# A graph network's dense branch directly behind its test, and its node table stored ahead of the keys and in two halves

## The chip, the core and the metric

The kernel runs on one core of a Trainium2 chip. The metric is the device time of one execution in microseconds (us), as the median of several runs. Five engines work side by side, each with its own stream of instructions: TensorE (PE in the profile: matmuls; PEld: its weight loads), VectorE (DVE), ScalarE (ACT), GpSimd (POOL) and SyncE (SP). They wait for each other through semaphores. DMA transfers are issued from the streams of SyncE, ScalarE and GpSimd.

## The reference, cut to what matters

There are 6250 nodes with 64 features and 200000 edges sorted by their target node. A first layer weighs each edge's message by a coefficient of its type; a second layer is two mean aggregations.

```python
h = jnp.maximum(_layernorm(x, axis=-1), 0.0)
# first layer: E edges, 32 types, 4 bases
coeff = w_comp[etype]
msg_b = jnp.einsum('ei,bio->ebo', h[src], weight)
msg = jnp.einsum('ebo,eb->eo', msg_b, coeff) * edge_norm[:, None]
x = x + jax.nn.relu(jax.ops.segment_sum(msg, dst, num_segments=N) + bias)
h = jnp.maximum(_layernorm(x, axis=-1), 0.0)
# second layer: twice mean-aggregate, with a relu between
mean = segment_sum(h[src], dst) / jnp.maximum(cnt, 1.0)[:, None]
h1 = jax.nn.relu(mean @ W1_l + b1 + h @ W1_r)
mean = segment_sum(h1[src], dst) / jnp.maximum(cnt, 1.0)[:, None]
x = x + mean @ W2_l + b2 + h1 @ W2_r
```

## The kernel before

**Set-up.** The edges' targets and sources are loaded by rows of 128. VectorE computes two things from them and from x: the *keys* (L1025, L1027; a pair of numbers for each edge, stored to DRAM by SyncE at L508) and the *node table* (the layer-normed, relu'd x: sums of squares L1033, ScalarE's square root L756, the scaled relu L1039; stored to DRAM as `tables[0]` from ScalarE's queue in two transfers, L762 for 48 rows of each partition and L764 for the 106 rows left). ScalarE counts with seven `Sign` activations (L767, `tile_cnt`), one for each of the `WC = 7` columns of thresholds, how many edge tiles lie below each of 784 windows' first targets. VectorE turns the counts into integers (L1055, L1056). GpSimd then waits for the table (L667, a semaphore value of 32: two transfers) and begins to gather node rows by an indirect DMA for each tile of 128 edges (L675, four to a group, eight groups with buffers of their own). After `KEYS_AFTER = 2` groups it gathers seven times from the stored keys (L690, with `tile_cnt_i` as indices), and from these VectorE finds each window's first edge (L1107 to L1119), which is what the main loop's key loads need.

**Main loop.** 49 steps of eight groups. For each group VectorE builds one-hot and weighted one-hot matrices (L1238, L1250, L1327, L1146), TensorE multiplies the gathered rows with them (L1613) and builds an edge-count matrix in windows (L1596), and ScalarE evicts it (L866, L869) and copies the next group's row indices (L744). A group's buffer is free for GpSimd when its matmul is done and its indices are copied.

**The end.** VectorE counts faults (cases that the fast path can't hold) and writes `fault_i`; each engine loads that value and branches. With no fault, the second layer runs as dense matmuls with the edge-count matrix: on TensorE `sage_dense` (L1780 sums times weights, L1791 transposes, L1801 times `W2_r`, L1771 the large matmuls of 512 columns), on VectorE `dense` (`hidden` L1500 to L1513, `output` L1529 and L1533). With a fault, `general` repeats the gather and loop twice. In the text of VectorE's and TensorE's streams `general` stands first:

```python
with dve.If(fault > 0):
    general()
with dve.Else():
    dense()
```

The inputs here have no fault. VectorE's last work ahead of the branch is the additions of L1275, and TensorE's is two small batches of L1780.

Of the kernel before, what the change touches and what calls it, by code (L numbers as in the profile page):

```python
# [6 lines left out]
def gnn_kernel(nc, x, src, dst, etype, weight_e, w_basis, w_comp, bias,  # L7
# [22 lines left out]
    ALU, ACT, AX = mybir.AluOpType, mybir.ActivationFunctionType, mybir.AxisListType.X  # L30

    P = 128
# [16 lines left out]
    TALL = BLK * P  # L49
# [4 lines left out]
    PAD_TILES = [max(0, min(TPG, GROUPS * TPG - (U - 1 - u) * TPG - -(-E // SUB))) for u in range(U)]  # L54
    XN = N // P
    XREST = N - XN * P
    KEYS_AFTER = 2
    XH = (XN + 2) // 2
    ST = U * TPG
    PAD = 1_000_000  # L60
# [47 lines left out]
    with ExitStack() as ctx:  # L108
# [3 lines left out]
        def sem(name):  # L112
            return ctx.enter_context(nc.semaphore(name))
# [215 lines left out]
        var_ready = sem("var_ready")  # L329
        std_ready = sem("std_ready")  # L330
        table_rows_ready = sem("table_rows_ready")
        table_stored = sem("table_stored")

        idx_ready = sem("idx_ready")
# [303 lines left out]
        def _(pool):  # L638
# [25 lines left out]
            pool.memset(faults[:, :], 0.0).then_inc(pool_consts, 1)  # L664
            pool.memset(acc[:, 1, :], 0.0).then_inc(pool_consts, 1)

            pool.wait_ge(table_stored, 32)  # L667
            pool.wait_ge(tiles_stored, 32)

            def gather_group(k, ready, it, u, tiles=TPG):  # L670
# [32 lines left out]
            fault = pool.value_load(fault_i[0:1, 0:1], min_val=0, max_val=1)  # L703
            with pool.If(fault > 0):
                for k in (1, 2):
                    pool.wait_ge(table_stored, 32 * k + 32)
                    gathers(k, idx_ready_sage)
            pool.nop()

# [1 line left out]
        def _(act):  # L711
# [44 lines left out]
            act.activation(stat[:, 3, 0:NBLK], stat[:, 2, 0:NBLK], ACT.Sqrt).then_inc(std_ready, 1)  # L756
            act.wait_ge(thr_ready, 1)
            act.wait_ge(tile_high_back, 16)
            for c in range(WC):
                if c == 3:  # L760
                    act.wait_ge(table_rows_ready, 1)
                    act.dma_start(tables[0][0:P * XN, :].rearrange("(p j) d -> p j d", p=P),  # L762
                                  xc[:, 0:XN, :]).then_inc(table_stored, 16)
                    act.dma_start(tables[0][P * XN:N, :], xc[0:XREST, XN, :]).then_inc(table_stored, 16)  # L764
                if c:
                    act.wait_ge(tile_signs, c)
                act.activation(scratch, tile_high, ACT.Sign, bias=thr[:, 2, c:c + 1], scale=-1.0,  # L767
                               accum_out=tile_cnt[:, c:c + 1]).then_inc(tile_signs, 1)
# [180 lines left out]
        def _(dve):  # L949
# [67 lines left out]
            for js in halves:  # L1017
# [4 lines left out]
            tr = ps[0:BLK, 6, 0:3 * P].rearrange("b (k n) -> b k n", k=3)  # L1022
            link(dve.tensor_copy(tiles_t[:, :, :], tr[:, 0:2, :]))
            dve.nop().then_inc(tiles_ready, 1)
            dve.scalar_tensor_tensor(out=keys_all[:, :, :, 0], in0=dst_rows_f, scalar=float(NBLK), in1=blk_of,  # L1025
                                     op0=ALU.mult, op1=ALU.add)
            link(dve.scalar_tensor_tensor(out=keys_all[:, :, :, 1], in0=blk_of, scalar=-float(P), in1=src_rows_f,  # L1027
                                          op0=ALU.mult, op1=ALU.add))
            dve.nop().then_inc(keys_ready, 1)

            for h, js in enumerate(halves):
                dve.wait_ge(squared, h + 1)
# [3 lines left out]
            link(dve.reciprocal(st[:, 1, :], st[:, 3, :]))  # L1036
            scale = st[:, 1, :].unsqueeze(2).to_broadcast([P, NBLK, D])
            dve.wait_ge(mid_ready, 2)
            link(dve.scalar_tensor_tensor(out=xc[:, 0:NBLK, :], in0=norm_mid, scalar=0.0, in1=scale,  # L1039
                                          op0=ALU.max, op1=ALU.mult))  # L1040
            dve.nop().then_inc(table_rows_ready, 1)

            by_group = tr.rearrange("b k (g t) -> b k g t", t=TPG)
            dve.tensor_reduce(low_high_t[:, 0, :], by_group[:, 0, :, :], axis=AX, op=ALU.min)
# [6 lines left out]
            link(dve.tensor_copy(meta_t[:, :, :], low_high_t[:, :, :]))  # L1051
            dve.nop().then_inc(meta_ready, 1)

            dve.wait_ge(tile_signs, WC)
            link(dve.tensor_scalar(tile_cnt[:, :], tile_cnt[:, :], 0.5, TALL / 2, ALU.mult, ALU.add))  # L1055
            link(dve.tensor_copy(tile_cnt_i[:, :], tile_cnt[:, :]))  # L1056
            dve.nop().then_inc(tile_cnt_ready, 1)

# [59 lines left out]
            link(dve.tensor_scalar(lens, lens, float(P * WVIS), None, ALU.is_gt, ALU.add, accum_out=faults[32:33, 3:4]))  # L1118
            link(dve.tensor_scalar(faults[32:33, 4:5], starts[:, NW - 1:NW], float(E - P * WVIS), None, ALU.is_lt))  # L1119
            dve.wait_ge(keys_stored, 16)  # L1120
            dve.wait_ge(table_stored, 32)
            dve.wait_ge(parts_ready, 1)
            dve.wait_ge(s_consts, CONST_DMAS)

# [410 lines left out]
            def dense():  # L1535

                dve.memset(parts2[:, :, HID:HID + 1], 1.0).then_inc(parts2_ready, 1)
                link = chain(chunk_step)
                for e, (blk0, w) in enumerate(UNITS):
                    hidden(e, blk0, w, link)  # L1540
                add_root(len(UNITS) - 1, link)
                dve.wait_ge(nodes_done, len(UNITS))
                for f in range(FULLC + 1):
                    output(f, f * 4, min(4, NBLK - f * 4))
# [1 line left out]

            aggregate(0)
            fault = last_blocks()
            with dve.If(fault > 0):
                general()  # L1550
            with dve.Else():
                dense()
            dve.nop()

        @block.tensor
        def _(pe):
# [204 lines left out]
            def dense(f, blocks, lo, hi):  # L1761

                buf, bank, halves = f % NBUF, f % NBUF if f < FULLC else NBUF, CH if f < FULLC else RESTH
                if lo == 0:
                    pe.wait_ge(a_loaded[buf], 16 * (f // NBUF + 1))
                    if f >= NBUF:
                        pe.wait_ge(conv_read, f + 1)
                    pe.sem_inc(pe_waited, 1)
                for q in range(lo, hi):
                    b = blocks[q]  # L1770
                    ins = pe.matmul(ps[0:H3W, bank, 0:halves * HDST], parts2[:, b, :],  # L1771
                                    a_buf[buf][:, 0:halves, b * HDST:(b + 1) * HDST],
                                    start=q == 0, stop=q == NBLK - 1)
                if hi == NBLK:
                    ins.then_inc(conv_mm, 1)
# [112 lines left out]
                pe.wait_ge(sums_ready, 3)  # L1888
                from_sums(D, [w2l_sb[0:D, :]])

            with pe.If(fault > 0):
                general()
            with pe.Else():
                sage_dense()
            pe.nop()


# [21 lines left out]
```

## Time and profile before

| | |
|---|---|
| runs shown | 2270.07 us median of 3 (2268.0 to 2272.64) |
| the profiled execution's own time | 2272.09 us |
| its span, first to last instruction | 2270.3 us |
| VectorE busy | 1852.2 us (82%) |
| GpSimd busy | 1518.5 us (67%) |
| TensorE matmul busy | 1499.1 us (66%) |
| ScalarE busy | 964.9 us (43%) |

The busy shares are means over three stretches that differ: the set-up to about 90 us, the main loop to about 2040 us, and the dense end. The profiled execution took 2.0 us more than the median, and 1.8 us of its time lie outside its span.

### The profile page before, as it was taken

Reading aid. Unit: us, or ns where it says so; the run is one execution under the profiler, and the core shown is the slowest. Engines: PE = TensorE matmul, PEld = TensorE weight load, DVE = VectorE, ACT = ScalarE, POOL = GpSimd, SP = SyncE. Lnnn points to the kernel's source line nnn. Section 1 sums busy time; section 2 is a strip of 40 time slices with the busy share of each in tenths; the row PEclk is TensorE's granted clock in tenths of the full one; section 3 lists DMA queues with packets and bytes.
Section 4 is the critical chain, followed back from the end, with each engine's and each line's share of the span. In section 5 each row is a group of like instructions: output and inputs, shape, how many; then the busy total and the mean of one; then the engine's idle time right before and its main releaser. Section 6 shows DMA issues by size and latency. Waiting matters only on the chain.

```text
span 2270.3 us, 55727 instructions
## 1 busy us (share of the span) xinstructions
PE 1499.1 (66%) x11820; PEld 849.1 (37%) x11821; DVE 1852.2 (82%) x7347; ACT 964.9 (43%) x3125; POOL 1518.5 (67%) x1594
## 2 busy tenths in 40 slices
PE   1266665666665665665766667667667667668999
PEld 1133333333333333333433333333333334335765
DVE  7699887988988988988988979979989989985400
ACT  4155444544444444444444445445444444441100
POOL 2777777777777777777777777777777777760000
PEclk7567655766756767767767858768768868878899
DMA  5323322323333334324325325335335435457384
GB/s 178 82 66 70 76 62 62 82 57 75 75 70 79 73 63 89 83 62 96 77 62 110 79 62 112 80 69 120 80 75 112 93 83 109 88 120 197 126 332 152
DMA packets 430348, 217.87 MB, mean 96 GB/s; under 512 B 320959, under 2 KB 378727, under 8 KB 429563
## 3 DMA queue, kind: packets, MB, share of 16 engines
q1 hardware_dynamic: 224599, 119.83, 18.5%
q0 software_dynamic: 50352, 52.12, 11.9%
q10 hardware_dynamic: 154884, 40.14, 8.8%
q8 instruction: 194, 3.18, 0.6%
q14 instruction: 319, 2.61, 0.4%
HBM read 166.39 MB, written 46.30 MB: 94 GB/s over the span
## 4 chain that ended last, share of the span: by engine, by line
POOL 34%; issue 19%; PE 19%; DVE 14%; DMA 9%; DVEq 2%; ACT 2%; ACTq 1%; POOLq 1%; SPq 0%
POOL rows L675 34%; DMA rows<-table,idx 8%; PE ps L1771 6%; PE ps L1596 5%; DVE arena_win L1250 4%; DVE arena_win L1238 4%; PE ps L1613 4%; PE ps L1780 1%; PE ps L1668 1%; ACT arena_win L869 1%; DVE wts L1146 1%; DVE arena_coef L1275 1%; PE ps L1801 1%; DVE hot L1327 0%; PE ps L1622 0%
## 5 line engine op out<-in xcount | busy, mean ns | idle before, releaser
L675 POOL DMA_INDIRECT rows<-table,idx x1563 | 1501.5, 961 | 514.2 <-issue 442.5
L1238 DVE TENSOR_SCALAR arena_win<-ps,keys 128x128 bf16<-128x128 f32 x2352 | 797.8, 339 | 138.9 <-PE ps L1596 135.8
L866 ACT ACTIVATE edge_rows_f<-ps 128x392 fp8e4<-128x392 f32 x784 | 388.5, 496 | 1058.0 <-PE ps L1596 1046.6
L1596 PE MATMUL ps<-arena_win 128*128 128x392 bf16 x2352 | 728.7, 440 | 163.8 <-DVE arena_win L1250 146.8
L1250 DVE TENSOR_SCALAR arena_win<-iota_q,key_rel 128x392 bf16<-128x392 f16 x2352 | 768.4, 327 | 0.0
L1613 PE MATMUL ps<-wts,rows 128*64 128x48 f32 x6272 | 352.5, 270 | 447.6 <-DMA rows<-table,idx 376.7
L1613 PEld LDWEIGHTS ps<-wts,rows 128*64 128x64 f32 x6272 | 303.8, 182 | 650.3 <-issue 569.1
L869 ACT ACTIVATE arena_win<-ps,neg_exact 128x392 bf16<-128x392 f32 x784 | 456.6, 582 | 0.0
L1596 PEld LDWEIGHTS ps<-arena_win 128*128 128x128 bf16 x2352 | 221.4, 117 | 419.4 <-issue 163.6
L1146 DVE TENSOR_TENSOR wts<-hot,ps 128x384 f32<-128x384 f32 x392 | 211.8, 540 | 0.0
L1668 PE MATMUL ps<-node_rows_a,arena_rows 128*97 128x512 fp8e4 x542 | 176.1, 456 | 6.3 <-DVE arena_coef L1275 4.7
L869 ACT ACTIVATION_READ_ACCUMULATOR arena_win<-ps,neg_exact (+1 forms) x784 | 159.5, 203 | 0.0
L1586 PE MATMUL ps<-comp_parts,types_hot 128*128 128x16 bf16 x1176 | 40.5, 173 | 117.7 <-DVE types_hot L1128 63.7
L1275 DVE TENSOR_TENSOR arena_coef<-arena_coef,ps 97x512 f32<-97x512 f32 (+1 forms) x145 | 98.4, 679 | 17.7 <-PE ps L1668 9.2
L1668 PEld LDWEIGHTS ps<-node_rows_a,arena_rows 128*97 128x97 bf16 x542 | 75.4, 151 | 65.9 <-issue 40.8
L1327 DVE TENSOR_TENSOR hot<-ps,arena_cols 128x96 f32<-128x96 f32 x392 | 96.4, 246 | 0.1
L1529 DVE TENSOR_TENSOR node_rows_a<-ps,recip_cnt 128x256 f32<-128x256 f32 (+1 forms) x13 | 5.3, 409 | 111.4 <-PE ps L1780 111.4
L1586 PEld LDWEIGHTS ps<-comp_parts,types_hot 128*128 128x128 bf16 x1176 | 37.3, 102 | 142.3 <-issue 127.1
L744 ACT ACTIVATE idx<-arena_cols 128x4 int32 (+1 forms) x400 | 80.6, 203 | 0.0
L1128 DVE TENSOR_SCALAR types_hot<-types,rel_of_p 128x1024 bf16<-128x1024 int32 x49 | 37.4, 762 | 51.5 <-issue 48.3
L1304 DVE TENSOR_TENSOR acc<-acc,ps 128x48 f32 x393 | 75.3, 192 | 0.2 <-DVE acc L1304 0.2
L1163 DVE TENSOR_TENSOR key_rel<-keys,arena_win 128x6 f32<-128x6 f32 x392 | 60.4, 154 | 4.2 <-DMA keys<-keys_dram 4.2
(188 smaller groups left out, 922.8 us busy)
## 6 DMA issues: line engine op xcount, KB each, us to landing
a_dram<-edge_rows_f SPq DMA_DIRECT2D x101, 392.0 KB
node_rows_a<-a_dram ACTq DMA_DIRECT2D x124, 256.0 KB
types<-types_dram SPq DMA_DIRECT2D x200, 128.0 KB
rows<-table,idx POOLq DMA_INDIRECT x1563
keys<-keys_dram SPq DMA_DIRECT2D x784, 3.0 KB
arena_cols<-a_dram SPq DMA_DIRECT2D x4, 3136.0 KB, 11.4
acc<-a_dram SPq DMA_DIRECT2D x4, 3136.0 KB, 14.4
arena_coef<-a_dram SPq DMA_DIRECT2D x4, 3136.0 KB, 11.0
```

What stands on the lines that cost most here:

```text
L675: pool.indirect_dma_start(rows[:, u, t, :], None, tables[k], bass.IndirectOffsetOnAxis(ap=idx[:, u, t:t + 1].bitcast(u32), axis=0),).then_ ...
L866: act.activation(a_half[:, s // HW, :, (s % HW) * WD:(s % HW + 1) * WD], win.rearrange("p (b d) -> p b d", d=WD), ACT.Copy, saturate=True)
L869: act.activation(above[:, :], win, ACT.Relu, bias=neg_exact[:, 0:1], accum_out=above_sum[:, bass.ds(it(WPS, s), 1)]).then_inc(win_read, 1)
L1146: return dve.tensor_tensor(into, hots.unsqueeze(2).to_broadcast([P, TPG, NB, WIN]), cf.unsqueeze(3).to_broadcast([P, TPG, NB, WIN]), ALU.mult)
L1238: dve.tensor_scalar(row_hot[:, j, v, :], iota_l, keys[:, 2 * u + j, v, 1:2], None, ALU.is_equal)
L1250: ins = dve.tensor_scalar(col_hot[:, j, v, :], iota_q[:, :], key_rel[:, u % 2, j, v:v + 1], None, ALU.is_equal)
L1275: dve.tensor_tensor(into, into, tile, ALU.add).then_inc(tile_added, 1)
L1327: dve.tensor_tensor(hot[:, u % 2, :, :], near, rel.unsqueeze(2).to_broadcast([P, TPG, WIN]), ALU.is_equal).then_inc(onehot_ready if k == 0 ...
L1596: ins = pe.matmul(ps[:, 3 + j, 0:WCOL], row_hot[:, j, v, :], col_hot[:, j, v, :], start=v == 0, stop=v == WVIS - 1)
L1613: ins = pe.matmul(ps[half * D:(half + 1) * D, slot, 0:2 * WIN], rows[:, u, t, :], weights[:, t, 2 * half:2 * half + 2, :].rearrange("p b w ...
L1668: ins = pe.matmul(ps[0:H3W, bank, 0:512], tile_parts[n], tile[:, :, n * HDST:(n + 1) * HDST], start=n == (2 if not upper and j == 0 and q ...
L1771: ins = pe.matmul(ps[0:H3W, bank, 0:halves * HDST], parts2[:, b, :], a_buf[buf][:, 0:halves, b * HDST:(b + 1) * HDST], start=q == 0, stop= ...
```

## The change

The node table is made before the keys instead of after them, its last operation is done in two halves, and each half is stored by a transfer of its own as soon as it is there. So three transfers are counted instead of two. ScalarE counts five columns of tiles instead of seven, and VectorE the other two. GpSimd gathers one group of rows ahead of the seven key gathers instead of two. At the end, the test on VectorE and TensorE is turned round, so that the dense path's instructions follow the branch directly, and `general` stands behind them.

```diff
-    KEYS_AFTER = 2
+    KEYS_AFTER = 1
+    COUNTS_DVE = 2
...
-            pool.wait_ge(table_stored, 32)
+            pool.wait_ge(table_stored, 48)
...
-            for c in range(WC):
-                if c == 3:
-                    act.wait_ge(table_rows_ready, 1)
-                    act.dma_start(tables[0][0:P * XN, :].rearrange("(p j) d -> p j d", p=P),
-                                  xc[:, 0:XN, :]).then_inc(table_stored, 16)
+            by_partition = tables[0][0:P * XN, :].rearrange("(p j) d -> p j d", p=P)
+            for c in range(WC - COUNTS_DVE):
+                if c == 0:
+                    act.wait_ge(table_half_ready, 1)
+                    act.dma_start(by_partition[:, 0:XH, :], xc[:, 0:XH, :]).then_inc(table_stored, 16)
+                if c == 1:
+                    act.wait_ge(table_half_ready, 2)
+                    act.dma_start(by_partition[:, XH:XN, :], xc[:, XH:XN, :]).then_inc(table_stored, 16)
                     act.dma_start(tables[0][P * XN:N, :], xc[0:XREST, XN, :]).then_inc(table_stored, 16)
...
-            dve.scalar_tensor_tensor(out=keys_all[:, :, :, 0], in0=dst_rows_f, scalar=float(NBLK), in1=blk_of,
-                                     op0=ALU.mult, op1=ALU.add)
-            link(dve.scalar_tensor_tensor(out=keys_all[:, :, :, 1], in0=blk_of, scalar=-float(P), in1=src_rows_f,
-                                          op0=ALU.mult, op1=ALU.add))
-            dve.nop().then_inc(keys_ready, 1)
...
-            link(dve.scalar_tensor_tensor(out=xc[:, 0:NBLK, :], in0=norm_mid, scalar=0.0, in1=scale,
-                                          op0=ALU.max, op1=ALU.mult))
+            for js in halves:
+                link(dve.scalar_tensor_tensor(out=xc[:, js, :], in0=norm_mid[:, js, :], scalar=0.0,
+                                              in1=scale[:, js, :], op0=ALU.max, op1=ALU.mult))
+                dve.nop().then_inc(table_half_ready, 1)
             dve.nop().then_inc(table_rows_ready, 1)
+            dve.scalar_tensor_tensor(out=keys_all[:, :, :, 0], in0=dst_rows_f, scalar=float(NBLK), in1=blk_of,
+                                     op0=ALU.mult, op1=ALU.add)
+            link(dve.scalar_tensor_tensor(out=keys_all[:, :, :, 1], in0=blk_of, scalar=-float(P), in1=src_rows_f,
+                                          op0=ALU.mult, op1=ALU.add))
+            dve.nop().then_inc(keys_ready, 1)
...
-            dve.wait_ge(tile_signs, WC)
-            link(dve.tensor_scalar(tile_cnt[:, :], tile_cnt[:, :], 0.5, TALL / 2, ALU.mult, ALU.add))
+            dve.wait_ge(tile_high_back, 16)
+            for c in range(WC - COUNTS_DVE, WC):
+                link(dve.tensor_scalar(arena_cols[:, 0:TALL], tile_high, thr[:, 2, c:c + 1], None, ALU.is_lt, ALU.add,
+                                       accum_out=tile_cnt[:, c:c + 1]))
+            dve.wait_ge(tile_signs, WC - COUNTS_DVE)
+            link(dve.tensor_scalar(tile_cnt[:, 0:WC - COUNTS_DVE], tile_cnt[:, 0:WC - COUNTS_DVE], 0.5, TALL / 2,
+                                   ALU.mult, ALU.add))
...
-            with dve.If(fault > 0):
+            with dve.If(fault < 1):
+                dense()
+            with dve.Else():
                 general()
-            with dve.Else():
-                dense()
...
-            with pe.If(fault > 0):
+            with pe.If(fault < 1):
+                sage_dense()
+            with pe.Else():
                 general()
-            with pe.Else():
-                sage_dense()
```

Two other waits on `table_stored` take the values of three transfers (VectorE's ahead of the main loop, GpSimd's in the fault path).

## Rows read from the trace of the kernel before

**Rows 1.** The page's costliest groups: GpSimd's gathers (busy us, mean ns; idle before)

```profile
L675 POOL DMA_INDIRECT rows<-table,idx x1563 | 1501.5, 961 | 514.2 <-issue 442.5
```

**Rows 2.** GpSimd's waits: us in total, times, longest us

```profile
POOL rows L675 <- DMA table<-xc: 38.2, 1, 38.2
POOL rows L675 <- ACT idx L744: 29.6, 97, 0.3
```

**Rows 3.** Timeline of the set-up, all engines: start us, us, engine, line

```profile
26.37 3.15 ACT L752 ACTIVATE xc<-arena_rows 128x1600 f32<-128x1600 f32 x2 [1.64 <-DVE arena_rows L1019]
...
28.48 1.90 DVE L1025 SCALAR_TENSOR_TENSOR arena_coef<-edge_rows_f,arena_cols 128x1664 f32<-128x1664 f32 x1 [0.15 <-DVE rows L1023]
...
32.32 3.61 DVE L1033 TENSOR_REDUCE stat<-xc 128x25 f32<-128x1600 f32 x2
...
36.34 1.67 ACT L767 ACTIVATE arena_coef<-arena_win,thr 128x1664 f32<-128x1664 f32 x1
...
36.96 3.42 DVE L1039 SCALAR_TENSOR_TENSOR xc<-arena_rows,stat 128x3136 f32<-128x3136 f32 x1
...
40.47 0.35 ACTq L762 DMA_DIRECT2D table<-xc  x1
...
40.86 0.32 ACTq L764 DMA_DIRECT2D table<-xc  x1
...
48.51 1.12 POOL L675 DMA_INDIRECT rows<-table,idx  x1 [38.15 <-DMA table<-xc]
...
48.97 0.17 DVE L1055 TENSOR_SCALAR tile_cnt<-tile_cnt 128x7 f32<-128x7 f32 x1 [6.92 <-ACT arena_coef L767]
```

**Rows 4.** Two slices of the set-up: busy by engine, clock, DMA share, GB/s

```profile
44.00:45.00 1.00, 0.00 (x0) 0.00 (x0) 0.00 (x0) 1.00 (x1) 0.00 (x0) 0.50 1.01 393
45.00:46.00 1.00, 0.00 (x0) 0.00 (x0) 0.00 (x0) 0.97 (x3) 0.00 (x0) 0.50 0.09 13
```

**Rows 5.** DMA issues, the keys' store: KB, us from issue to landing

```profile
keys_dram<-arena_coef SPq DMA_DIRECT2D x1, 1664.0 KB, 6.7
```

**Rows 6.** Timeline, VectorE beside the first gathers

```profile
53.62 1.87 DVE L1075 TENSOR_TENSOR arena_coef<-edge_rows_f 128x1651 f32<-128x1651 f32 x1
...
53.98 2.32 POOL L675 DMA_INDIRECT rows<-table,idx  x1 [0.30 <-issue]
55.52 1.87 DVE L1076 TENSOR_SCALAR_CACHE_REDUCE arena_coef<-arena_coef 128x1651 f32<-128x1651 f32 x1
56.60 0.94 POOL L675 DMA_INDIRECT rows<-table,idx  x1 [0.30 <-issue]
...
72.87 0.35 DVE L1107 TENSOR_SCALAR_CACHE_REDUCE arena_coef<-arena_rows,thr 112x128 f32<-112x128 f32 x1 [7.06 <-DMA arena_rows<-keys_dram,tile_cnt_i]
```

**Rows 7.** Timeline around the branch at the end

```profile
2077.83 1.41 DVE L1275 TENSOR_TENSOR arena_coef<-arena_coef,ps 97x512 f32<-97x512 f32 x2 [0.35 <-PE ps L1668]
...
2079.38 2.17 PE L1780 MATMUL ps<-from_parts,arena_coef 97*128 97x33 f32 x18 [0.94 <-DVE arena_coef L1275]
2083.97 0.27 DVE L1500 TENSOR_SCALAR recip_cnt<-ps 128x1 f32<-128x1 f32 x1 [4.73 <-issue]
...
2085.30 0.40 PE L1791 MATMUL ps<-ident,acc 128*32 128x128 f32 x1 [3.75 <-DVE acc L1505]
```

**Rows 8.** The chain, at VectorE's first return to the main loop's head

```profile
227.33 1.93 issue
```

**Rows 9.** TensorE by stretch in the dense end: length, busy, granted clock (1.00 is 2.4 GHz), DMA share, GB/s

```profile
2079.38:2083.90 4.52, 2.17 (x18) 1.00 0.44 164
2085.30:2104.19 18.89, 18.89 (x86) 0.50 0.00 1
...
2107.80:2121.40 13.60, 13.60 (x99) 1.00 0.01 1
2121.40:2128.12 6.72, 6.72 (x21) 0.50 0.63 221
```

**Rows 10.** Timeline, the last instruction shown: the last store's issue

```profile
2267.60 0.51 ACTq L919 DMA_DIRECT2D out<-node_rows_a  x1
```

More of the change, by code:

```diff
@@ L331, in gnn_kernel @@
         table_rows_ready = sem("table_rows_ready")
+        table_half_ready = sem("table_half_ready")
         table_stored = sem("table_stored")
@@ L705, in _ @@
                 for k in (1, 2):
-                    pool.wait_ge(table_stored, 32 * k + 32)
+                    pool.wait_ge(table_stored, 32 * k + 48)
                     gathers(k, idx_ready_sage)
@@ L1120, in _ @@
             dve.wait_ge(keys_stored, 16)
-            dve.wait_ge(table_stored, 32)
+            dve.wait_ge(table_stored, 48)
             dve.wait_ge(parts_ready, 1)
```

## The prediction

> **What bounds the kernel now.** I read the page's costliest groups first, then GpSimd's waits, then the timelines of the set-up and of the branch.
>
> GpSimd sets the main loop's pace. It makes 1563 gathers, 0.961 us each, and of its 514.2 us of idle time 442.5 are the 0.3 us that every issue costs [rows 1]. Its waits hold one long entry, 38.2 us for the node table; a wait for ScalarE's index copies is never longer than 0.3 us, the same as plain issue [rows 2]. So once the first gather starts at 48.51, GpSimd runs without a hole to its last one, and what moves its start moves the loop's end by as much, as long as the other engines keep ahead.
>
> The start is a chain: keys on VectorE from 28.48, sums from 32.32, scaled relu from 36.96 to 40.38, store at 40.47, landing, gather at 48.51 [rows 3].
>
> At the end GpSimd is done and the chain passes to VectorE and TensorE. VectorE's last addition ends at 2079.24, its next operation begins at 2083.97, and the 4.73 us between belong to no releaser [rows 7]. That operation needs the first of the 18 small matmuls that begin at 2079.38, so about 2079.8 is when its data are there. TensorE finishes those at 2081.55 and stands for 3.75 us, waiting for VectorE [rows 7].
>
> **The change, part by part.**
>
> *Table ahead of keys.* VectorE's sums begin where the keys began, 32.32 − 28.48 = 3.84 us sooner. Their input, ScalarE's squares, is there: the first half of 26.37 to 29.52 is done by about 27.95, and the second by 29.52, ahead of the second sum at 30.3 [rows 3]. The scaled relu then begins at 36.96 − 3.84 = 33.12, and its 3.42 us are split 25 to 24: half one is there at 34.9, half two at 36.65.
>
> *Storing in halves.* The 1.57 MB left at 393 GB/s, 4.0 us, and the rate had collapsed in the slice from 45 [rows 4]; so bytes moved from 41.0, 0.5 us behind the issue at 40.47. The first gather came at 48.51, 3.5 us behind the large transfer's end, with the landing of the small one issued at 40.86 and GpSimd's own start between [rows 3]. Now half one moves from 35.4 to 37.5 and half two from there to 39.4; the gather, 3.5 later, would start at 42.9. The keys' store, issued at 40.4, overlaps the small transfer's last stretch; I take 0.2 for it. First gather at 43.1 instead of 48.51: **−5.4**. Bounds: with no overlap −5.6. If ScalarE's wait for the tile row, now ahead of the first store, lasts until where its first count stood (36.34, rows 3), the halves move back to back until 40.8, 1.4 later; if the keys slow the rest by another 1 us, −3.0 is what is left.
>
> *Keys behind the table.* They cost VectorE the same 3.8 us, now from 36.7 to 40.4. Their store took 6.7 us to land, with the tile row's broadcast ahead of it on its queue [rows 5]; so it lands by 47.1 at the latest. The two small stores of group bounds queue behind it on SyncE's queue as they queued behind the table's traffic before.
>
> *Two counts on VectorE.* Seven on ScalarE ran from 36.34 to 48.94, 1.80 each; VectorE idled 6.92 us for them, from 42.05 [rows 3]. Now five run from 35.4 to 44.4. VectorE's own two are of the kind of L1076, 1.87 us [rows 6], with the accumulator read and the wait about 2.0, from 42.2 to 46.1. So the conversion comes at 46.2 instead of 48.97, 2.8 sooner, and ScalarE's five no longer decide.
>
> *One group ahead of the key gathers.* The first group runs 43.1 to 48.1 at 0.94 + 0.30 [rows 6], past both the counts (46.5) and the keys' landing (47.1): GpSimd doesn't wait. The number of gathers is unchanged, so their order costs GpSimd nothing; but the key rows come a group sooner. VectorE had 65.81 − 48.97 = 16.8 us of other work ahead of its 7.06 us wait for them [rows 3, 6]. It arrives now at 46.2 + 16.8 = 63.0. The key rows landed at 72.87; less 5.4, less one group (5.0, or 7.6 with the stalls below), they land at 60 to 62.5. So VectorE starts the windows' search at 63.0, 9.9 sooner, and the loop's first step too. That is more than GpSimd's 5.4, so the buffers come free in time; its surplus is idle time of VectorE and worth nothing.
>
> *Stalls of the first gathers.* One issued at 53.98 took 2.32 us and ended 0.8 after VectorE's two-input L1075 did; the one issued at 56.60, beside L1076, took 0.94 [rows 6]. The three such operations and the gathers remain; only which gather is hit changes. I take 0, bounds ±1.2.
>
> Here a rule of the Trainium skill is weighed (SBUF — State Buffer, section "SBUF: two separate sides"): while VectorE runs an operation in a mode that takes the shared port pair, GpSimd can't write descriptors. If the counts ran in such a mode, the first group would be held by both of them. The row of L1076 shows a compare with an accumulator that held none; by the row the sum is the one below, by the rule it would be −9.8, the third rival.
>
> *The branch.* A return to the loop's head, also a jump to far instructions, cost VectorE 1.93 us [rows 8]; the jump over `general` lies in the 4.73. Without it VectorE starts when its data are there, 2079.9, and gives the first hidden unit 1.3 us later (2083.97 to 2085.30 before), at 2081.2. TensorE is then bound by its own small matmuls, until 2081.55, and goes on at 2081.6 instead of 2085.30: **−3.7**. Lower bound: 0, if the dense code has to be fetched behind the branch just as long; the trace has no untaken branch of this size.
>
> *The clock behind it.* TensorE's granted clock was 1.00 until 2083.90, 4.5 us after the small matmuls began and in its idle stretch, then 0.50 for the 18.89 us of small matmuls until 2104.19, and came back at 2107.80, in the large ones [rows 9]. It fell a second time at 2121.40 with TensorE fully busy, again behind small matmuls, for 6.72 us [rows 9]. So filling the idle stretch doesn't by itself keep the clock: the stretch is still of small matmuls. I let it fall at the same 2083.9. Then 2.3 us of work run at 1.00 that ran at 0.50, which saves as much again: **−2.3**. Bounds: 0 (it falls at 2081.6) and 11.3 (it never falls: half of 18.89 and half of the 3.6 to 2107.80).
>
> *The new jump.* At the end VectorE and TensorE must now jump over `general`. Their last work precedes the last store's issue at 2267.60 [rows 10], and the span ends at 2270.3, 2.7 later, with the store's landing. A jump of 1.93 hides in that; if that cover is gone, 4.73 would add 2.0. I take 0.
>
> **Sum.** −5.4 − 3.7 − 2.3 = −11.4 on the profiled execution's 2272.09, which gives 2260.7. That execution lay 2.0 above the median of the runs shown; from the median 2270.07 the forecast is **2258.7 us**. No change is told from faster or slower within 0.2%, 4.5 us.
>
> **The rivals.**
> - *The clock stays at 1.00 through the small matmuls.* −5.4 − 3.7 − 11.3 = −20.4: 2249.7. For it: the first fall came in an idle stretch that goes. Against it: the second came without idleness.
> - *The jump's time isn't given back.* The transfers, whose engines were still 0.44 busy in the stretch around the branch [rows 9], also delay a straight fetch, or the compare and not the distance costs the 4.73. Then −5.4 alone: 2264.7, or 2267.1 at the start's lower bound. Against it: the loop's head shows far jumps to be dear, and nothing else is between.
> - *VectorE's counts hold the first gathers.* Issued beside two counts, they would end 0.8 behind each, as beside L1075: the group ends about 1.6 later. −9.8: 2260.3. Against it: the gather at 56.60.
> - *The gathers slow down: not faster.* A gather's mean is 0.961 where an undisturbed one takes 0.94, because VectorE's operations hold some. VectorE now leads by 4.5 us more, and if this puts more of them beside its two-input operations, each 0.001 us in the mean costs 1.6 us. At 0.968 the gain is gone, and from 0.971 the kernel is slower by over 0.2%, 2274.6 and up. For it: a third more of such stalls suffices. Against it: VectorE follows the gathers once it has caught up, so the phase is that of before.
>
> **How the numbers follow.** Chances: the forecast 0.62, with a range of its own of 2254 to 2264 (start −3.0 to −5.6 and ±1.2, branch to −3.0, clock 0 to −5); clock stays 0.12; jump not given back 0.08; counts hold the gathers 0.09; gathers slow down 0.09, of which 0.04 slower and 0.05 no change. The range takes in the first four: 2251 to 2266, and leaves out the last and the far part of the second. Faster: 0.62 + 0.12 + 0.09 + half of the 0.08 = 0.87. Same: 0.05 + 0.04 = 0.09. Slower: 0.04.
>
> **What would show it.** Right: first gather at 42 to 45 and no GpSimd wait over 0.3 us behind it; VectorE's wait for the key rows gone and L1107 near 63; VectorE's first dense operation within 1 us of its last addition, and TensorE's hole of 3.75 us gone; a low clock that begins near the old point. Wrong: a GpSimd wait for keys or counts, a gather mean over 0.965, a hole still at the branch, or work of VectorE or TensorE behind the last store's landing.

## The result, and the profile after

The changed kernel takes 2257.99 us (median of 6, 2254.54 to 2262.73), the kernel before 2268.58 (6 runs beside them, 2266.58 to 2272.64). The ratio is 0.9951, with an interval of 0.9941 to 0.9961: faster by 11.1 us, between 8.8 and 13.4. Differences in us, here and at the experiments, are worked out from the recorded ratios; the two medians alone lie 10.6 apart. The forecast was 2258.7. The profiled execution took 2261.56 us, with a span of 2259.7, 10.6 less than the span of before.

The set-up first: the timeline of after, GpSimd's and VectorE's part (start us, duration, engine, line; the wait behind it in brackets).

```profile
27.77 3.61 DVE L1033 TENSOR_REDUCE stat<-xc 128x25 f32<-128x1600 f32 x2
...
34.41 0.35 ACTq L765 DMA_DIRECT2D table<-xc  x1
...
36.23 0.33 ACTq L768 DMA_DIRECT2D table<-xc  x1
...
40.16 0.40 SPq L510 DMA_DIRECT2D keys_dram<-arena_coef  x1
...
41.42 1.12 POOL L677 DMA_INDIRECT rows<-table,idx  x1 [31.06 <-DMA table<-xc]
41.93 1.95 DVE L1063 TENSOR_SCALAR_CACHE_REDUCE arena_cols<-arena_win,thr 128x1664 f32<-128x1664 f32 x1 [0.20 <-DVE meta_t L1058]
42.84 0.95 POOL L677 DMA_INDIRECT rows<-table,idx  x1 [0.31 <-issue]
...
45.91 0.38 DVE L1066 TENSOR_SCALAR tile_cnt<-tile_cnt 128x5 f32<-128x5 f32 x1
...
47.73 0.94 POOL L692 DMA_INDIRECT arena_rows<-keys_dram,tile_cnt_i  x1 [1.44 <-DMA keys_dram<-arena_coef]
...
55.75 1.78 DVE L1087 TENSOR_TENSOR arena_coef<-node_rows_a 1x1562 f32<-1x1562 f32 x1 [1.50 <-DMA node_rows_a<-tiles_dram]
...
64.33 0.35 DVE L1119 TENSOR_SCALAR_CACHE_REDUCE arena_coef<-arena_rows,thr 112x128 f32<-112x128 f32 x1 [0.17 <-DVE comp_parts L1114]
64.89 0.94 POOL L677 DMA_INDIRECT rows<-table,idx  x1 [0.30 <-issue]
...
2030.55 0.94 POOL L677 DMA_INDIRECT rows<-table,idx  x1 [0.30 <-issue]
```

Against [rows 3], the first gather comes 7.09 us sooner, at 41.42. The 1.44 us ahead of the first key gather are new: GpSimd has finished its single group at 46.3 and stands until the keys have landed. L1119 is the search that was L1107 in [rows 6]; its wait of 7.06 us is gone. The transfers of after show why the table is there so early: length of the slice, granted clock, DMA share and GB/s stand at each row's end.

```profile
38.00:39.00 1.00, 0.00 (x0) 0.00 (x0) 1.00 (x2) 0.97 (x3) 0.00 (x0) 0.50 1.14 418
39.00:40.00 1.00, 0.00 (x0) 0.00 (x0) 1.00 (x1) 1.00 (x1) 0.00 (x0) 0.50 0.12 24
```

The two halves are through soon after 39.0; in [rows 4] the same drop came at 45.

In the loop part of this lead is lost, and 1.7 us of it come back between the last gather and the dense end. Here are the first gather of the third group and the last gather of all, of before; those of after are the last two rows of the first fence.

```profile
71.44 0.96 POOL L675 DMA_INDIRECT rows<-table,idx  x1 [0.30 <-issue]
...
2034.98 0.94 POOL L675 DMA_INDIRECT rows<-table,idx  x1 [0.30 <-issue]
```

The lead is 6.55 us at the third group (71.44 to 64.89) and 4.43 at the last gather. The mean of a gather is the same to 1 ns, 961, on the page of after, so the rival in which the gathers slow down fell:

```profile
L677 POOL DMA_INDIRECT rows<-table,idx x1563 | 1501.9, 961 | 507.2 <-issue 446.2
```

At the branch, the timeline of after:

```profile
2071.69 1.41 DVE L1287 TENSOR_TENSOR arena_coef<-arena_coef,ps 97x512 f32<-97x512 f32 x2 [0.35 <-PE ps L1680]
...
2073.25 2.46 PE L1792 MATMUL ps<-from_parts,arena_coef 97*128 97x33 f32 x18 [0.94 <-DVE arena_coef L1287]
...
2073.67 0.16 DVE L1512 TENSOR_SCALAR recip_cnt<-ps 128x1 f32<-128x1 f32 x1 [0.32 <-PE ps L1792]
...
2075.52 0.40 PE L1803 MATMUL ps<-ident,acc 128*32 128x128 f32 x1
```

VectorE's last addition ends at 2073.10 and its first dense operation begins 0.57 later. In [rows 7] 4.73 us lay between. TensorE's hole of 3.75 is gone. Its stretches in the dense end of after (length, busy, granted clock, DMA share, GB/s), to be held against [rows 9]:

```profile
2073.25:2074.97 1.72, 1.72 (x16) 1.00 1.03 405
2075.52:2094.41 18.89, 18.89 (x87) 0.50 0.15 57
2094.41:2098.86 4.45, 4.45 (x12) 0.50 0.00 0
2098.86:2112.26 13.40, 13.40 (x99) 1.00 0.01 1
2112.51:2115.92 3.41, 3.41 (x11) 0.50 0.48 128
```

The clock falls 1.7 us behind the first small matmul, not 4.5, and the stretch up to the large matmuls is as long as before, 18.89 us. The second low stretch is half as long, 3.41 for 6.72.

The last store is issued at 2256.59, against [rows 10] 11.01 sooner:

```profile
2256.59 0.51 ACTq L924 DMA_DIRECT2D out<-node_rows_a  x1
```

The span ends 3.11 us behind that, 2.70 before. By these points the 10.6 us of the span come from: set-up and loop −6.13 (first small matmul 2079.38 to 2073.25), hole at the branch −3.65 (from that matmul to the first transpose, L1791 before and L1803 after, 5.92 to 2.27), clock −1.23 (from there to the last store), end +0.41.

### The profile page after: what moved, and what is told of

It reads as the page before. It is cut to its first block, busy times and chain, and to the rows that moved or that the text cites. A ratio compares the mean times of both kernels' runs of the same rounds, so it can differ in the third digit from the quotient of the medians.

```text
span 2259.7 us, 55734 instructions
## 1 busy us (share of the span) xinstructions
PE 1487.0 (66%) x11820; PEld 839.4 (37%) x11821; DVE 1859.3 (82%) x7352; ACT 962.7 (43%) x3121; POOL 1520.0 (67%) x1594
## 3 DMA queue, kind: packets, MB, share of 16 engines
q8 instruction: 192, 3.15, 0.6%
## 4 chain that ended last, share of the span: by engine, by line
POOL 47%; issue 20%; PE 15%; DMA 8%; DVE 6%; ACT 1%; POOLq 1%; DVEq 1%; SPq 1%; ACTq 0%
POOL rows L677 47%; DMA rows<-table,idx 7%; PE ps L1783 6%; PE ps L1608 3%; PE ps L1625 3%; DVE arena_win L1262 1%; DVE arena_win L1250 1%; PE ps L1792 1%; PE ps L1680 1%; ACT arena_win L874 1%; PE ps L1813 1%; POOLq L675 0%; DVE arena_coef L1287 0%; PE ps L1803 0%; DMA arena_rows<-in_dst 0%
## 5 line engine op out<-in xcount | busy, mean ns | idle before, releaser
L1625 PE MATMUL ps<-wts,rows 128*64 128x48 f32 x6272 | 345.1, 266 | 477.0 <-DMA rows<-table,idx 421.2
L1625 PEld LDWEIGHTS ps<-wts,rows 128*64 128x64 f32 x6272 | 297.4, 178 | 681.6 <-issue 602.0
```

The source lines that it names most:

```text
L1625: ins = pe.matmul(ps[half * D:(half + 1) * D, slot, 0:2 * WIN], rows[:, u, t, :], weights[:, t, 2 * half:2 * half + 2, :].rearrange("p b w ...
```

## The experiments

The clock, the loop and the branch move in one sum, so three points of each profiled execution were set side by side: the first gather of the third group (**G3**), the last gather (**GL**), and the first small matmul of the dense end, the x18 row of L1780 or L1792 (**M**). The three stretches between them and the last store's issue (**S**) are the loop, its drain and the dense end.

| kernel | G3 | GL − G3 | M − GL | S − M |
|---|---|---|---|---|
| before | 71.44 | 1963.54 | 44.40 | 188.22 |
| the change | 64.89 | 1965.66 | 42.70 | 183.34 |
| e1_branch | 70.88 | 1962.60 | 43.79 | 183.38 |
| e2_start | 64.46 | 1964.20 | 43.62 | 188.59 |
| e4_two_groups | 64.01 | 1960.48 | 43.59 | 183.35 |
| e6_wide | 64.81 | 1961.67 | 43.95 | 179.83 |
| e8_again | 65.67 | 1967.01 | 41.72 | 180.19 |
| e3_counts_act | 66.73 | 1961.65 | 43.95 | 183.32 |
| e5_whole | 65.90 | 1963.30 | 43.83 | 183.36 |
| e7_both | 63.00 | 1965.31 | 43.28 | 179.85 |
| e9_wide_ahead | 63.31 | 1961.28 | 43.09 | 174.97 |
| e10_whole_two | 65.42 | 1967.35 | 43.77 | 183.33 |

**The branch alone.** The kernel before with only the two tests turned:

```diff
-            with dve.If(fault > 0):
-                general()
-            with dve.Else():
+            with dve.If(fault < 1):
                 dense()
+            with dve.Else():
+                general()
...
-            with pe.If(fault > 0):
-                general()
-            with pe.Else():
+            with pe.If(fault < 1):
                 sage_dense()
+            with pe.Else():
+                general()
```

> The kernel before with the branch's new order alone. Theory (three separate gains: start, branch, clock): VectorE's first dense operation comes 0.6 us behind its last addition instead of 4.7, TensorE's hole of 3.75 us goes, the set-up and the loop stay as they were: 3.7 us less than before, about 2265, give or take 1.5 for where TensorE's clock falls. Rival (the start alone made the whole gain, the branch only moves a wait): no change from before, 2268.6.

Measured: 2262.77 us against 2268.17, ratio 0.9974 (0.9962 to 0.9986), −5.9 us, more than expected. In the profile 2.1 us of the gain lie ahead of M, where nothing was edited. The timeline of e1_branch shows both engines going straight on:

```profile
2075.71 1.41 DVE L1275 TENSOR_TENSOR arena_coef<-arena_coef,ps 97x512 f32<-97x512 f32 x2 [0.35 <-PE ps L1668]
...
2077.69 0.16 DVE L1500 TENSOR_SCALAR recip_cnt<-ps 128x1 f32<-128x1 f32 x1 [0.32 <-PE ps L1780]
...
2079.27 0.28 PE L1791 MATMUL ps<-ident,acc 128*32 128x128 f32 x1
```

From the end of the addition (2077.12) to the transpose it is 2.15 us, 6.06 before. S − M falls from 188.22 to 183.38, by 4.84, more than the hole's 3.7. The rest is the clock: TensorE's stretches of e1_branch show it falling 3.1 us behind the first small matmul, when 29 matmuls have run; in [rows 9] 18 had. Altogether the clock is low for 27.3 us here.

```profile
2077.27:2080.36 3.09, 3.09 (x29) 1.00 1.02 395
2080.36:2100.84 20.48, 20.48 (x86) 0.50 0.03 11
...
2114.50:2121.32 6.82, 6.82 (x21) 0.50 0.64 228
```

**The start alone.** The changed kernel with the tests as they were; the edit is the one above, the other way round.

> The changed kernel with the branch's old order, so the table, the counts and the order of the gathers alone. Theory: the first gather comes at 41.5 to 43, the last one 4.4 to 6.5 us sooner than before, VectorE's 4.7 us at the branch are back: 5 to 7 us less than before, about 2262.5, and its gain and that of the branch alone add up to the whole change's 10.6. Rival (the start made the whole gain): 2258, as the changed kernel.

Measured: 2264.26 us against 2268.17, ratio 0.9979 (0.9970 to 0.9988), −4.8, a little under the 5 to 7 expected. The hole is back in the timeline of e2_start:

```profile
2077.14 0.27 DVE L1512 TENSOR_SCALAR recip_cnt<-ps 128x1 f32<-128x1 f32 x1 [5.00 <-issue]
...
2078.95 0.40 PE L1803 MATMUL ps<-ident,acc 128*32 128x128 f32 x1 [4.50 <-DVE acc L1517]
```

S − M is 188.59, near the 188.22 of before. The two parts alone give −5.9 and −4.8, together −10.7, and the whole change −11.1: they add up, with intervals of 2.0 to 2.7 us to either side. A theory in which the start makes the whole gain falls.

**Two groups ahead of the keys.** Does the early search of VectorE bring anything, and does the wait for the keys cost?

```diff
-    KEYS_AFTER = 1
+    KEYS_AFTER = 2
```

> The changed kernel with two groups of rows gathered ahead of the key gathers again. Theory (GpSimd's count of gathers sets the loop, VectorE's lead is worth nothing): the 1.4 us that GpSimd waits for the keys' landing goes, VectorE's first step comes some 4 us later, and the time is that of the changed kernel less 0 to 1.4 us: 2256.5 to 2258. Rival (the earlier first step of VectorE is part of the gain): 3 to 5 us more than the changed kernel, 2261 to 2263.

Measured: 2255.06 us against 2268.17, ratio 0.9945 (0.9932 to 0.9958). The timeline of e4_two_groups:

```profile
52.00 1.47 POOL L692 DMA_INDIRECT arena_rows<-keys_dram,tile_cnt_i  x1 [0.30 <-issue]
...
65.44 0.34 DVE L1119 TENSOR_SCALAR_CACHE_REDUCE arena_coef<-arena_rows,thr 112x128 f32<-112x128 f32 x1 [2.14 <-DMA arena_rows<-keys_dram,tile_cnt_i]
```

The keys' wait is gone, VectorE waits 2.14 us for its rows and searches 1.1 later, and G3 comes 0.9 sooner than in the changed kernel. The time is not worse; 0.9945 against 0.9951 is too little to be told apart. So the part of VectorE's lead that this takes away, 1.1 us at the search and 2.0 against G3, is worth nothing that shows; the rest of the lead was not taken away in any run. What one group ahead costs is GpSimd's wait.

**The counts back on ScalarE.** `COUNTS_DVE = 0` instead of 2, nothing else.

> The changed kernel with all seven tile counts on ScalarE. Theory (the keys' landing at 47.2 decides when the key gathers can start, the counts only nearly): the conversion comes 1.5 us later, at about 47.5 to 48, the key gathers start 0.3 to 0.8 us later than at 47.7, VectorE's first step 1.5 us later; the time is 0.3 to 0.8 us more than the changed kernel's, not to be told from it. Rival (the counts on VectorE are a part of the gain): 3 us or more. Rival (they hold the first gathers): 1.5 us less.

Measured: 2263.20 us against 2271.71, ratio 0.9964 (0.9950 to 0.9978). The changed kernel itself, measured again beside it (e8_again, below), gave 0.9955, so the counts' place can't be told from nothing. In the timeline of e3_counts_act the wait ahead of the key gathers is now for the counts:

```profile
48.87 1.06 POOL L692 DMA_INDIRECT arena_rows<-keys_dram,tile_cnt_i  x1 [1.84 <-DVEq L1069]
```

It ends 1.1 us later than the wait for the keys in the changed kernel, though only 0.3 later than in e8_again, whose whole set-up ran 0.8 late (first gather 42.26); here the first gather is at 42.16, and G3 1.1 behind e8_again's.

**The table in one transfer.** Halves are computed as in the change, and stored together:

```diff
-                if c == 0:
-                    act.wait_ge(table_half_ready, 1)
-                    act.dma_start(by_partition[:, 0:XH, :], xc[:, 0:XH, :]).then_inc(table_stored, 16)
                 if c == 1:
                     act.wait_ge(table_half_ready, 2)
-                    act.dma_start(by_partition[:, XH:XN, :], xc[:, XH:XN, :]).then_inc(table_stored, 16)
+                    act.dma_start(by_partition, xc[:, 0:XN, :]).then_inc(table_stored, 16)
```

> The changed kernel with the table stored by one transfer of 48 rows a partition, issued where the second half is issued now, and the small one behind it. Theory (the halves let the store begin 1.8 us sooner, and GpSimd's start follows the landing): first gather about 2.8 us later, at 44.2; but the wait of 1.4 us for the keys goes, so GpSimd is 1.4 us behind from there on: 1 to 2 us more than the changed kernel, 2259 to 2260. Rival (the small transfer behind decides the landing, and the halves are worth nothing): first gather at 41.4 to 42, time unchanged.

Measured: 2261.33 us against 2271.71, ratio 0.9957 (0.9944 to 0.9971), no different from e8_again's. Its timeline shows where the halves' lead goes, first to the first gather and then to the first key gather:

```profile
43.59 1.12 POOL L677 DMA_INDIRECT rows<-table,idx  x1 [33.23 <-DMA table<-xc]
...
48.77 0.94 POOL L692 DMA_INDIRECT arena_rows<-keys_dram,tile_cnt_i  x1 [0.30 <-issue]
```

The first gather is 2.17 us later than in the changed kernel (1.33 later than in e8_again, 42.26), but the key gathers only 1.04 (0.17; 48.60 there). With one group ahead of them, the keys' landing sets when GpSimd goes on: behind halves it stands and waits, behind the whole table it arrives when they are there.

Does the halves' lead count when two groups stand ahead? The same edit with `KEYS_AFTER = 2`:

> The table in one transfer, with two groups of rows ahead of the key gathers. Theory (the halves bring GpSimd's start forward by 1.3 to 2 us, but with one group ahead the wait for the keys takes that back): with two groups no wait takes it back, the first gather comes at 43.6, the first key gather at about 54 instead of the 52.0 with halves, and the time is 1.5 to 2 us over two groups with halves, 0.995 to 0.996 of before. Rival (the halves are worth nothing to GpSimd anyway): first key gather at 52 to 52.5.

Measured: 2263.95 us against 2270.82, ratio 0.9967 (0.9955 to 0.9979). The first key gather came where the theory had it, against 52.00 with halves (e4_two_groups):

```profile
54.29 2.18 POOL L692 DMA_INDIRECT arena_rows<-keys_dram,tile_cnt_i  x1 [0.30 <-issue]
```

Beside e4_two_groups (64.01) and e7_both (63.00) its G3 of 65.42 is 1.4 to 2.4 us later, so in these profiles the 1.3 us that the halves bring at the first gather (41.76 and 41.72, against 43.05) are still there at the third group when two groups stand ahead. The time rose by more, though its interval just overlaps that of e4_two_groups (0.9932 to 0.9958); the loop of this profile is the longest of the table, 1967.35.

**How much does the same kernel scatter?** The changed kernel, unedited:

> The changed kernel itself once more, beside the three below. Theory (the 2 us that the gathers lost between their start and their end, and the place where TensorE's clock falls, are scatter of one execution): first gather within 0.5 us of 41.4, the last one elsewhere by up to 2 us than 2030.6, the clock's fall 1.4 to 4.5 us behind the first small matmuls; time 0.994 to 0.996 of before. Rival (the loss in the loop belongs to the change, by VectorE's longer lead): last gather within 0.5 us of 2030.6.

Measured: 2259.89 us against 2271.71, ratio 0.9955 (0.9941 to 0.9968). The first gather comes 0.84 us later than in the first profile of the change, more than the 0.5 expected, and the last gather 2.1 later. Of one set-up there are four profiles (the change, e2, e6, e8): G3 lies between 64.46 and 65.67, but the loop between 1961.67 and 1967.01. GpSimd's busy time from G3 to GL, in before, the change, e6_wide and e8_again (length, busy, gathers), shows what differs:

```profile
71.44:2034.98 1963.54, 1489.91 (x1555) 0.71 0.37 81
64.89:2030.55 1965.66, 1491.98 (x1555) 0.72 0.38 81
64.81:2026.48 1961.67, 1487.96 (x1554) 0.71 0.36 81
65.67:2032.68 1967.01, 1493.07 (x1555) 0.72 0.37 81
```

The idle time left over is 473.6 to 473.9 us in all four; what scatters is the gathers' own time, by 5.1 us or 3.3 ns each. The loop's loss of 2.1 us behind the change is of this kind, and inside that.

The dense end scatters too. S − M is 180.19 here, 3.15 less than in the first profile of the change, because TensorE's clock is low once and not twice:

```profile
2078.42:2098.90 20.48, 20.38 (x81) 0.50 0.00 0
2098.90:2140.00 41.10, 41.10 (x260) 1.00 0.37 136
```

**Large matmuls among the small ones.** If it is the stretch of small matmuls that brings TensorE's clock down, 21 added matmuls of 512 columns, whose results nothing reads, should bring it back; they are new work.

```diff
+            def wide(n):
+                for _ in range(n):
+                    pe.matmul(ps[0:H3W, 2, 0:512], parts1[:, NBLK - 1, :], last_tiles[0][:, :, 0:HDST],
+                              start=True, stop=True)
...
                         sums_hidden(e + 2)
+                    if e < 2:
+                        wide(4)
...
                     times_w2r(e)
+                    if 0 < e < 4:
+                        wide(3)
...
                 sums_hidden(e)
+            wide(4)
             pe.wait_ge(fault_known, 1)
```

> The changed kernel with 21 extra matmuls of 512 columns, written to a bank that nothing reads, set between the small matmuls of the dense end. Theory (TensorE's clock falls there because the stretch holds small matmuls only): the clock stays at 1.00 from the branch to the end, the low stretch of about 24 us and the second one of about 4 us go, which saves 11 to 14 us for 4.5 us of extra matmuls: 7 to 9 us less than the changed kernel, about 2250. Rival (the clock falls at that place whatever the columns are): the extra matmuls cost 4.5 to 9 us, 2262 to 2267.

Measured: 2254.65 us against 2268.17, ratio 0.9943 (0.9923 to 0.9963), too near 0.9951 to tell apart. TensorE's stretches of e6_wide:

```profile
2070.43:2072.12 1.69, 1.69 (x16) 1.00 1.02 401
2072.12:2082.38 10.26, 10.26 (x43) 0.50 0.28 108
2082.38:2126.29 43.91, 43.91 (x295) 1.00 0.20 74
```

The clock still falls, 1.7 us behind the first small matmul and before any added one has run, but it is back after 10.3 us instead of 23.9 (2074.97 to 2098.86), and doesn't fall again. So the theory's clock of 1.00 throughout missed, and the rival's loss of 4.5 to 9 us did not come either. S − M is 3.5 us less than in the first profile of the change, but only 0.4 less than in e8_again, where nothing was added and the second low stretch stayed away by itself. What the added matmuls bring in the mean is not shown.

Both edits together, two groups ahead of the keys and the added matmuls:

> The changed kernel with two groups of rows ahead of the key gathers and with the 21 extra matmuls of 512 columns in the dense end. Theory (the two are independent): the 1.4 to 3 us of the one and the 3 us of the other add up, 4.5 to 6 us less than the changed kernel, about 2252.5, and the fastest here. Rival (the extra matmuls' gain was a lucky fall of the clock): as two groups alone, 2255 to 2256.

Measured: 2255.45 us against 2271.71, ratio 0.9925 (0.9911 to 0.9938), clear of e8_again's 0.9955 against the same runs of the kernel before, by 6.8 us (4.4 by the medians). G3 is 2.7 sooner than there. The first low stretch lasts 10.24 us and no second follows, as in e6_wide, and S − M is 179.85; but beside e8_again's 180.19 that is little, and the ratio's interval overlaps that of e4_two_groups (0.9932 to 0.9958). So the rival, two groups alone, is not excluded by time.

Then four more of them ahead of the first small matmuls, where TensorE stood idle:

```diff
                 multiply_last(q)
+            wide(4)
             pe.wait_ge(rest_copied, 1)
```

> Two groups ahead of the key gathers and the extra matmuls, with four more of 512 columns placed in TensorE's idle 1.4 us ahead of the first small matmuls, where they cost nothing. Theory (the clock falls behind a stretch of idle time and small matmuls, and wide ones placed ahead of the fall hold it): no low stretch in the dense end, where the kernel without these four had one of 10 us; 5 us less than that one, 0.990 of before. Rival (the fall there doesn't hang on what stands right ahead of it): the low stretch of 10 us stays, 0.9925 of before.

Measured: 2251.55 us against 2270.82, ratio 0.9920 (0.9906 to 0.9933), the lowest of the study. In its profile the clock never falls in the dense end:

```profile
2067.68:2070.56 2.88, 2.88 (x22) 1.00 1.02 401
2070.56:2120.00 49.44, 49.44 (x334) 1.00 0.20 77
```

S − M is 174.97, 4.9 less than in e7_both, where the low stretch lasted 10.24 us and so cost half of it, 5.1. In the timed runs the step from e7_both is not shown: 0.9920 and 0.9925 lie well within each other's intervals. The profiled execution, 2247.34 us, was the fastest of five (up to 2254.21), and whether the others held the clock as well is open.

## Why the prediction came out as it did

**The start, −5.4: near in size, through other steps, and partly by luck.** Up to M the profiles of before and after differ by 6.13 us; e2_start gives −4.8 in time. On the way: the first gather came at 41.42, not 43.1. VectorE's sums began 4.55 us sooner (27.77), of which 3.84 were forecast; the other 0.7 are luck, for they were there ahead of everything that was changed (L1020, the first reduction of the set-up, began at 20.13, as L1015 at 20.83 before, and at 20.97 in e8_again). And GpSimd followed the table's bytes by 2.4 us, not 3.5. Then came what the prediction had excluded, and had named as a sign of being wrong: "GpSimd doesn't wait" failed at the key gathers. The keys landed when forecast (issued at 40.16, with 6.7 from issue to landing: 46.9, with 47.1 as the bound), but the group ahead of them, forecast to end at 48.1, ended at 46.3, and GpSimd stood for 1.44 us. e4_two_groups shows that the second group would have covered it. The stalls of the first gathers, taken at 0, gave back 0.9 us: the way from the first gather to G3 grew by 0.5 only (22.93 to 23.47), with 1.44 of wait in it. The 2.1 us that the loop then loses are within what the same kernel scatters. So is much of the 6.13: the four profiles of this set-up lead before's at M by 5.0 to 9.0 us, and e1_branch, with before's set-up, by 2.1. No run turns the order of table and keys alone; its 3.84 us are read from the timeline.

**VectorE's lead, worth nothing: right as far as it was tried.** The search came at 64.33, forecast 63.0; a wait of 1.50 us for the tile row (L1087) lay in its 16.8 us of other work and was not foreseen. In e4_two_groups VectorE waits for the key rows again, its search comes 1.1 us later, and the time is no worse.

**The counts: right.** The conversion came at 45.91, forecast 46.2. The two counts took 1.95 us each, with gathers of 0.95 beside them, so the rival in which they hold GpSimd fell. By the rule weighed there (the Trainium skill, SBUF — State Buffer, section "SBUF: two separate sides") the group would have been held, had the counts run in a mode that takes the shared port pair; the trace shows no hold.

**The branch, −3.7: right.** 3.65 in the profile of after. The 4.73 us belonged to the jump: VectorE's idle time goes when the jump goes (0.57 in the change and in e1_branch) and comes back with it (5.00 in e2_start). The transfers have little part in it: their share is 1.03 where nothing is held (e1_branch, 2077.12 to 2079.30), and 0.45 (before, 2079.24 to 2083.97) and 0.91 (e2_start, 2072.14 to 2077.14) where VectorE stands for 4.73 and 5.00 us, 0.3 more at twice the share. So the rival in which transfers or the compare hold a straight fetch fell. The Trainium skill (Runtime: NRT & Kernel Launch, section "Instruction fetch mechanics") says that a taken branch to a page which the engine hasn't fetched ahead stalls until that page has come; the traces agree that VectorE stands behind a jump over a large block, for 4.7 to 5.0 us here; no row shows the fetch itself.

**The clock behind it, −2.3: the step that failed.** The prediction let the clock "fall at the same 2083.9", 4.5 us behind the first small matmul. It fell 1.7 us behind it in the change, and 3.1, 4.0, 1.7 and 1.5 in e1, e8, e6 and e7. The sign of being right that it named, "a low clock that begins near the old point", did not come. The point belongs neither to the small matmuls' start nor to the work done. What the turned branch gives beyond the stretch up to the first transpose is 0.9 to 1.2 us. In the change all 1.2 of it come behind the large matmuls' start, where the second low stretch is shorter; in e1_branch 1.0 come ahead of it (from the first transpose to the first large matmul 17.72 us, 18.70 before). S − M is the same to 0.06 us in six profiles in which the clock fell at different points (the change, e1, e3, e4, e5, e10). What they share is the time at the low clock, both stretches together: 27.3 us, as 23.9 + 3.4 in four of them and as 20.5 + 6.8 in e1 and e5. Before, TensorE was busy at the low clock for 29.3 us (22.46 + 6.83). Half of the 2.0 between is 1.0, an estimate, and explains most of the measured 0.9 to 1.2. The low stretches of before, and the first one of the change:

```profile
2083.87:2107.76 23.89, 22.46 (x94) 0.50 0.01 2
2121.41:2128.24 6.83, 6.83 (x21) 0.50 0.64 225
...
2074.97:2098.86 23.89, 23.89 (x100) 0.50 0.14 55
```

So a later fall is no gain and an earlier one no loss, as long as the low time adds up to the same. It does not always: in e8_again, the changed kernel unedited, the clock was low for 20.5 us only, and from the first transpose on 4.1 us are gained against before (182.30 to 178.19). The term of 2.3 lies between the 1.2 and the 4.1 of these two profiles of one kernel, so its size says nothing for it; what failed is the way to it, by the point of the fall. Why the low time is shorter in one execution was not tried.

**The new jump, 0: too small by 0.1 to 0.5.** The span ends 2.84 to 3.17 us behind the last store's issue in the ten profiles with the turned branch, and 2.70 and 2.63 in the two without. Which instruction of the end takes it is not shown.

So the forecast sum of −11.4 stands against −10.6 in the profile and −11.1 in time. In that one profile the start came out 0.7 larger than its term, the clock 1.1 smaller, the jump 0.4 dearer: the sum is nearer than its terms because they err to both sides, and that is luck. What held as it was worked out are the branch and the counts.

## What to carry to other kernels

Put the path that is taken first behind a test, on every engine of the critical chain: a jump over a large block costs the critical chain what the idle row behind the branch shows, and here turning the test returned nearly all of it (3.65 of TensorE's 3.75 us). When a start is brought forward, look at each input that was covered by the old start: here the keys became the wait, and the group moved behind them was the cover. Don't price a clock by the point at which it fell in a single profile; add up how long it is low, compare from one fixed event to another, and take a second profile of the same kernel before calling the difference a gain.

## What the runs showed of the hardware

With the jump over `general` VectorE stood for 4.73 us with the DMA engines half idle and for 5.00 with them nearly all busy, where the first return to the loop's head took 1.93 [rows 8], and 0.57 with the dense path straight behind the test. What makes the one jump dearer than the other was not tried.

The first small matmuls ran at 2.4 GHz for 1.4 to 4.5 us before TensorE fell to 1.2 GHz, in kernels whose matmuls ahead of it are the same (1.39 in e3_counts_act, 4.50 in e2_start). In the plain order it came back 20.5 or 23.9 us later, in the large matmuls, and fell a second time for 6.8 or 3.4 us, or not at all; with large ones strewn among the small it came back after 10.2; with four of them in the idle time ahead it did not fall in the one profile taken.

A compare with accumulator on VectorE (1.95 us) left gathers issued beside it at 0.95. The loop's length differed by 5.3 us between executions of one set-up, nearly all of it in the gathers' own time, 958 ns in the mean in e6_wide and 962 in e8_again: a gain of a few us in front of a long loop is seen in many runs only.
